# Quantising the down projection's weights behind the last score tile, and another order of work up to the first gate

## The chip, the cores and the metric

One Trainium2 chip, 8 cores. Each core computes one of the 8 sequences by itself, with the same program and the same weights; there is no exchange between cores. The metric is the device time of the slowest core in microseconds (us).

## The reference

Per core: x is 512 x 256 in fp32. Pre-norm attention with 32 heads of 8 columns and a relative position bias, then a pre-norm feed-forward stage whose weights are quantised to three values per group of 64.

```python
def ternary_quant(w, g=64):
    w = w.astype(bfloat16); w_g = w.reshape(-1, g)
    scale = clip(mean(abs(w_g), -1), 1e-8)
    q = clip(round(w_g / scale), -1, 1)
    return w + ((q * scale).reshape(w.shape) - w)

x = x + attention(layernorm(x))            # softmax(q k^T / sqrt(8) + bias) v, then wo
h = layernorm(x)                           # 512 x 256
gate, up = split(h @ ternary_quant(w_gate_up).T)        # 1024 columns each
h = silu(gate) * up
out = x + rms_norm(h) @ ternary_quant(w_proj).T
```

## The kernel before

Everything is written out by hand: each engine has one queue in a fixed order, and semaphores join them.

**Attention.** The 32 heads are taken in 16 units u of two heads. A unit has 8 score tiles T(u, i) of 128 x 512 (TensorE, `scores`, L864). VectorE adds the bias and takes the row maximum of each (L774, `maxima`). GpSimd splits the maxima of a unit in three bf16 parts (`split_max`), TensorE transposes them (M, `max_T`, L871), ScalarE copies them, a DMA puts them in the operands, and TensorE computes the scores again, transposed and shifted by the maximum (S, `shifted`, L886), with the near part of the bias added (N, L896). ScalarE takes exponentials (L815), and TensorE multiplies by the values (V, L917), in fp32.

The score tiles, M and the group sums of the quantisation share three PSUM banks in turn (`bank_of`): a turn waits until the turn three before it has been read.

**The order.** `tensor_order` writes out TensorE's whole list once, from the string `OPENING` and then `ROUND` again and again, a letter for each step: T, S, N, V, M as above and Q for a group sum. One pass of `ROUND` is 16 tiles, two units: a round. VectorE's, ScalarE's and GpSimd's queues follow that list. The round of units 14 and 15 has no tiles left.

**Quantisation** (`quantisation`). The weights come in 12 steps of 128 x 512: steps 0 to 7 are gate and up, 8 to 11 the down projection, two of its eight row blocks j in each. A step b is `magnitudes` (ScalarE: absolute value and sign), `group_sums` (TensorE: Q, four column strips), `scales` (VectorE: from PSUM to bf16), `over_half` (VectorE: the comparison, `OVER_AFTER` = 3 tiles later), and `difference` and `signed` (GpSimd: two operations of 128 x 512 each). Sums 0 to 2 lie in `OPENING`, sums 3 to 11 in the five full rounds, two in each and one in the last.

**Behind the last tile.** VectorE runs `earlier_groups`: the reciprocals of the softmax sums of groups 0 to 5 and the products with them. Groups 6 and 7 don't go through DRAM: TensorE transposes them (L1200, L1207), VectorE normalises (`normalise`, L1070 and L1071), TensorE transposes back (`back_transpose`, L1214), ScalarE copies (L1159). `project` (L1227) is the output projection, two products per tile t of 128 rows (t from 0 to 3), fp32.

**Up to the first gate.** `moments(t)` on VectorE: y = projection + x (L1087), statistics (L1090, L1091), variance (L1093). `layer_root(t)` on GpSimd: the power -0.5 (L1028). `norm(t)` on VectorE: (y - mean) * rstd in fp32 (L1100), the fp16 high part (L1104), the fp16 rest (L1105). `transpose_x(t)` on TensorE: four transpositions of 128 x 128 (L1242). `copy_x(t)` on ScalarE (L1164). `fill(n)` (L1235) is n products of zeros with 512 columns whose result isn't used, before each transposition: `FILLS` = (4, 3, 3).

**Feed-forward.** n = 0 to 15: two halves of 256 rows, eight blocks j in each. `gate_up(n)` is eight products (L1255), `gates(n)` the silu (ScalarE, L1171), `hidden(n)` its product with up (VectorE, L1114), `square(n)` (ScalarE, L1182), `add_squares(n)` (GpSimd), `down(n)` four products in fp32 (L1268). TensorE's order is gate_up(0), gate_up(1), down(0), gate_up(2), down(1), and so on.

Of the kernel before, what the change touches and what calls it, by code (L numbers as in the profile page):

```python
# [64 lines left out]
ROUND = "STNVTTMSNQSTTNVTSNTTSNTSMNTSTQVNTTSTNVTT"  # L65
# [6 lines left out]
MAGS_AT = {(2 + b, 3): b for b in range(STEPS)}  # L72


def tensor_order():
# [6 lines left out]
    def place_in_order(letter):  # L82
        n = done[letter]
# [20 lines left out]
TILES_AHEAD = {b: sum(turn[0] == "tile" for turn in TURNS[:TURN_OF["sum", b, 0]]) for b in range(STEPS)}  # L104
# [38 lines left out]
def build(nc, x, wqk_t, wv_t, wo_t, rel_x, w_gu, w_p, fixed, out):  # L143
    with ExitStack() as ctx:
# [39 lines left out]
        quantise = quantisation(nc, d, sb, sem)  # L184
        projections = project_qkv(nc, d, sb, sem, x, wqk_t, wv_t, wo_t, rel_x, w_gu, w_p, fixed)
# [53 lines left out]
def quantisation(nc, d, sb, sem):  # L239
# [7 lines left out]
    w_dif = sb("w_dif", [P, WB], BF16)  # L247
    signs_ready = sem("signs_ready")
# [3 lines left out]
    hat_ready = d["hat_ready"] = sem("hat_ready")  # L252

# [23 lines left out]
    def scales(dve, b, bank):  # L277
        dve.wait_ge(sums_done, b + 1)
        if b >= 2:
            dve.wait_ge(hat_ready, b - 1)  # L280
        nc.vector.tensor_scalar(w_scale[:, b % 2], ps[:, bank, :], 1.0 / QG, 1e-8, ALU.mult, ALU.max
                                ).then_inc(scale_ready, 1)

    def over_half(dve, b):
        dve.wait_ge(scale_ready, b + 1)
        nc.vector.scalar_tensor_tensor(out=w_over[:, b % 2], in0=w_scale[:, b % 2], scalar=0.5 + 2.0 ** -9,
                                       in1=w_abs[:, b % MAG_BUFS], op0=ALU.mult, op1=ALU.is_lt).then_inc(over_ready, 1)

# [1084 lines left out]
```

## Time and profile before

| | us |
|---|---|
| median of 3 runs | 188.95 (188.57 to 189.25) |
| the profiled execution: time | 188.84 |
| its span, slowest core (core 3) | 187.1 |
| spans of the cores | 184.9 to 187.1 |
| TensorE, VectorE busy | 94%, 76% |
| ScalarE, GpSimd busy | 58%, 57% |
| last tile's maximum begins / first gate product / down(0) | 131.5 / 153.1 / 154.9 |

Times in the profile count from the span's start. PE is TensorE's products, PEld its weight loads, DVE VectorE, ACT ScalarE, POOL GpSimd. The ends of products are modelled and overlap the following product, so the distance between starts is what one costs.

### The profile page before, as it was taken

The numbers are of one execution on the slowest core, as the hardware profiler recorded it, in microseconds if no ns is written. First come the engines' busy times: TensorE is split into PE (matmuls) and PEld (weight loads), VectorE is DVE, ScalarE is ACT, GpSimd is POOL, SyncE is SP. The second block draws the span as 40 slices with busy tenths as digits, with TensorE's granted clock in tenths as the row PEclk, the third lists the DMA queues.
The fourth block names the chain that finished last, engine by engine and source line by source line (L and its number), as shares of the span: only waits on it lengthen the run. The fifth ranks groups of instructions, "written<-read, shape, count | busy, mean of one in ns | idle before, by whom it ended". The sixth has DMA issues, their size and how long they took to land.

```text
span 187.1 us, 5562 instructions; the slowest of 8 cores (184.9 to 187.1 us)
## 1 busy us (share of the span) xinstructions
PE 175.2 (94%) x2193; PEld 91.2 (49%) x2193; DVE 142.7 (76%) x384; ACT 108.8 (58%) x169; POOL 105.9 (57%) x175
## 2 busy tenths in 40 slices
PE   2989999999999999999999999999989999999992
PEld 1754533232445344444444434444433658888881
DVE  1847985888999999999999999999991597123212
ACT  2125213254759869979979799667788134542430
POOL 5630654162358979989899998889400124433341
PEclk9999999999999999999999999999999999999997
DMA  5759433706462331724425343001000000001001
GB/s 122 222 19 160 131 102 109 212 29 176 155 201 71 118 95 31 208 87 103 145 94 153 113 127 121 30 7 66 26 4 0 0 4 0 0 0 60 0 2 56
DMA packets 9099, 15.70 MB, mean 84 GB/s; under 512 B 1544, under 2 KB 5937, under 8 KB 9073
## 3 DMA queue, kind: packets, MB, share of 16 engines
q1 hardware_dynamic: 7697, 11.63, 23.1%
q0 software_dynamic: 944, 3.41, 5.9%
q8 instruction: 17, 0.28, 0.7%
q10 hardware_dynamic: 432, 0.30, 0.7%
q14 instruction: 9, 0.07, 0.1%
HBM read 10.72 MB, written 3.67 MB: 77 GB/s over the span
## 4 chain that ended last, share of the span: by engine, by line
PE 69%; DVE 14%; issue 5%; ACT 4%; DMA 4%; POOL 2%; POOLq 0%; DVEq 0%; ACTq 0%
PE ps L886 11%; PE ps L864 11%; DVE ps L774 9%; PE ps L917 9%; PE ps L1255 7%; PE ps L1268 7%; PE ps L896 4%; PE ps L617 3%; DMA q_op<-max_rows 2%; PE ps L642 2%; ACT probs L815 2%; PE ps L924 2%; PE ps L1227 2%; PE ps L273 2%; PE ps L871 1%
## 5 line engine op out<-in xcount | busy, mean ns | idle before, releaser
L774 DVE CUSTOM_DVE_ANT_0 ps<-ps,toep 128x512 f32<-128x512 f32 x128 | 85.4, 718 | 5.3 <-PE ps L864 4.1
L815 ACT ACTIVATE probs<-ps 128x1024 f32<-128x1024 f32 x64 | 64.9, 1025 | 21.8 <-PE ps L896 21.1
L864 PE MATMUL ps<-k_op,q_op 72*32 72x512 bf16 x480 | 44.0, 381 | 0.2
L886 PE MATMUL ps<-q_op,k_op 123*32 123x512 bf16 x512 | 39.8, 380 | 1.2 <-ACT probs L815 0.7
L917 PE MATMUL ps<-probs,v_st 128*16 128x512 f32 x256 | 33.2, 592 | 0.0
L864 PEld LDWEIGHTS ps<-k_op,q_op 72*32 72x32 bf16 x480 | 12.8, 94 | 22.6 <-DVE row_max L774 11.8
L896 PEld LDWEIGHTS ps<-near_t,hot 96*32 96x32 bf16 x512 | 14.3, 96 | 13.4 <-issue 5.0
L896 PE MATMUL ps<-near_t,hot 96*32 96x160 bf16 (+2 forms) x512 | 20.6, 228 | 0.0
L886 PEld LDWEIGHTS ps<-q_op,k_op 123*32 123x32 bf16 x512 | 13.2, 96 | 13.7 <-issue 4.7
L1114 DVE TENSOR_TENSOR probs<-probs,ps 128x256 f32<-128x256 f32 x16 | 6.7, 420 | 15.3 <-PE ps L1255 13.7
L774 DVE DVE_READ_ACCUMULATOR2_ANT row_max<- 128x1 f32 x128 | 18.3, 143 | 0.0
L1268 PE MATMUL ps<-w_pT,probs 128*128 128x256 f32 x64 | 16.7, 383 | 0.0
L1255 PE MATMUL ps<-xnT,w_guT 128*128 128x256 f16 x128 | 16.4, 273 | 0.0
L1047 POOL TENSOR_TENSOR probs<-probs 128x256 f32<-128x256 f32 x12 | 8.7, 725 | 13.1 <-ACT probs L1182 13.1
L736 POOL CAST max_parts<-row_max 128x8 bf16<-128x8 f32 x16 | 5.4, 337 | 17.9 <-DVE row_max L774 17.8
L1171 ACT ACTIVATE probs<-ps 128x256 f32<-128x256 f32 x16 | 6.2, 385 | 15.5 <-PE ps L1255 15.5
L292 POOL TENSOR_TENSOR w_dif<-w_abs,w_dif 128x512 bf16<-128x512 bf16 x12 | 13.9, 1158 | 0.9
L296 POOL TENSOR_TENSOR w_dif<-w_dif,w_over 128x512 bf16<-128x512 bf16 x12 | 13.9, 1158 | 0.9
L1255 PEld LDWEIGHTS ps<-xnT,w_guT 128*128 128x128 bf16 x128 | 12.4, 98 | 3.5 <-ACT xnT L1164 0.5
L291 POOL TENSOR_TENSOR w_dif<-w_scale,w_abs 128x512 bf16<-128x512 bf16 x12 | 13.9, 1156 | 0.0
L1028 POOL TENSOR_TENSOR rstd<-var_eps,consts 128x1 f32<-128x1 f32 x4 | 2.5, 629 | 19.1 <-DVE var_eps L1093 19.1
L1268 PEld LDWEIGHTS ps<-w_pT,probs 128*128 128x128 f32 x64 | 10.9, 190 | 1.0
(129 smaller groups left out, 241.3 us busy)
## 6 DMA issues: line engine op xcount, KB each, us to landing
q_op<-parts_scr SPq DMA_DIRECT2D x8, 288.0 KB
k_op<-parts_scr SPq DMA_DIRECT2D x24, 96.0 KB
w_raw<-in_w_gu POOLq DMA_DIRECT2D x4, 512.0 KB, 5.9
parts_scr<-split SPq DMA_DIRECT2D x12, 128.0 KB, 3.0
ctx_scr<-ctx_sb SPq DMA_DIRECT2D x6, 256.0 KB, 4.0
w_raw<-in_w_p POOLq DMA_DIRECT2D x2, 512.0 KB, 6.4
wqk<-in_wqk_t SPq DMA_DIRECT2D x2, 384.0 KB, 6.5
x_sb<-in_x SPq DMA_DIRECT2D x2, 256.0 KB, 4.1
```

Of the source, the lines that this page charges most:

```text
L291: chain.link(nc.gpsimd.tensor_tensor(w_dif[:], w_scale[:, b % 2], w_abs[:, b % MAG_BUFS], ALU.subtract))
L292: chain.link(nc.gpsimd.tensor_tensor(w_dif[:], w_abs[:, b % MAG_BUFS], w_dif[:], ALU.add))
L296: chain.link(nc.gpsimd.tensor_tensor(w_dif[:], w_dif[:], w_over[:, b % 2], ALU.mult))
L774: nc.vector.tensor_tensor_reduce(out=ps[:, bank, :], in0=ps[:, bank, :], in1=toep[:, P * qt:P * qt + S][:, ::-1], scale=1.0, scalar=-3.0e3 ...
L815: nc.scalar.activation(probs[:, T * pair + kt], ps[:, bank:bank + 2, :], ACT.Exp).then_inc(exp_done, 1)
L864: last = nc.tensor.matmul(ps[c:c + STRIP, bank_of("tile", u, i), :], q_op[0:QK_ROWS, head, P * qt + c:P * qt + c + STRIP], k_op[0:QK_ROWS, ...
L886: last = nc.tensor.matmul(ps[c:c + STRIP, shift_bank(u, kt) + s, :], k_op[0:ALL_ROWS, head, P * kt + c:P * kt + c + STRIP], q_op[0:ALL_ROW ...
L896: last = nc.tensor.matmul(ps[32 * j:32 * j + 32, shift_bank(u, kt) + s, lo:hi], hot[:], near_t[:, off:off + hi - lo], start=False, stop=Tr ...
L917: last = nc.tensor.matmul(ps[32 * h:32 * h + VW, CTX_BANK, :], v_st[:, kt, GH * g + h, :], probs[:, T * (h // 2) + kt, h % 2, :], start=(k ...
L1047: nc.gpsimd.tensor_tensor(sq_sum, sq_sum, squares[n % 2], ALU.add).then_inc(sq_added, 1)
L1255: last = nc.tensor.matmul(ps[:, banks[n % 2], 0:HALF_S], w_guT[:, i % C, first:first + P], x_T[:, i, cols], start=(i == 0), stop=(i == 2 * ...
L1268: last = nc.tensor.matmul(ps[:, DOWN[half][v], 0:D], hidden_T[n % 3][:, P * v:P * v + P], w_pT[:, j, :], start=(j == 0), stop=(j == NF - 1 ...
```

## The change

Steps 8 to 11 of the quantisation (`LATE`) are moved. `ROUND` has one Q instead of two; a Q of a late step is left out until the sixteenth M is placed, and from there on each letter T stands for a Q. The order is then: M15, S14.1, N14.1, Q8, S14.2, Q9, Q10, N14.2, V6.3, Q11, S14.3 and so on. Q3 to Q7 lie in the five full rounds, one in each. The late steps get buffers of their own in `rest` and `split`, and `magnitudes` other places. On VectorE `scales` 8 to 11 and `over_half` 8 and 9 stand ahead of `earlier_groups`, `over_half` 10 and 11 beside `hidden(0)` and `hidden(1)`. On GpSimd `difference` waits for the scale alone. Steps 8 and 9 and the difference of 10 stand ahead of the roots, the rest between and behind them. down(0), (2), (4) and (6) wait for their step.

Up to the first gate: x of tile 1 is added by TensorE (`add_input`, with the identity), and the statistics of tile 1 are read from PSUM; ScalarE copies that tile to y (`copy_second`). `norm` becomes `centre` (VectorE), `high_of` (ScalarE: the high half) and `low_of` (VectorE). For tiles 0 and 1 the halves are transposed and copied apart (`transpose_half`, `copy_half`); tiles 2 and 3 as before. `c_last` has 128 columns, zero outside the last 64, and the back-transposition fills all rows.

```diff
-ROUND = "STNVTTMSNQSTTNVTSNTTSNTSMNTSTQVNTTSTNVTT"
+ROUND = "STNVTTMSNQSTTNVTSNTTSNTSMNTSTVNTTSTNVTT"
...
-MAGS_AT = {(2 + b, 3): b for b in range(STEPS)}
+MAGS_AT = {at: b for b, at in enumerate(((2, 3), (3, 3), (4, 3), (5, 3), (7, 3), (8, 3), (10, 3), (11, 3),
+                                         (12, 3), (13, 3), (13, 6), (14, 3)))}
+LATE = range(GU_STEPS, STEPS)
...
     def place_in_order(letter):
+        tiles_over = done["M"] == NP
+        if letter == "T" and tiles_over:
+            letter = "Q"
+        elif letter == "Q" and done["Q"] in LATE and not tiles_over:
+            return
...
     def difference(chain, b):
-        chain.eng.wait_ge(over_ready, b + 1)
+        chain.eng.wait_ge(scale_ready, b + 1)
...
+        chain.link(nc.gpsimd.memset(d["c_last"][:], 0.0))
...
+        for b in LATE[:2]:
+            quantise["difference"](chain, b)
+            quantise["signed"](chain, b)
+        quantise["difference"](chain, LATE[2])
         ff["gpsimd"](pool, chain)
...
         for u in range(NP):
             maxima(u)
+        for b in LATE:
+            quantise["scales"](dve, b, bank_of("sum", b, 0))
+        for b in LATE[:2]:
+            quantise["over_half"](dve, b)
         ff["earlier_groups"](dve, chain)
...
-    FILLS = (4, 3, 3)
+    FILLS = ((4, 1), (1, 2), (1,))
...
-        for t in range(T):
-            layer_root(t)
+        layer_root(0)
+        layer_root(1)
+        d["difference"](chain, LATE[3])
+        layer_root(2)
+        layer_root(3)
+        d["signed"](chain, LATE[2])
+        d["signed"](chain, LATE[3])
...
+        def centre(t):
+            dve.wait_ge(y_ready, t + 1)
+            if t >= 2:
+                dve.wait_ge(xs_ready, t - 1)
+            nc.vector.tensor_scalar(yc[:, t % 2], y[:, t, :], mean_var[:, t % 2, 0:1], None, ALU.subtract
+                                    ).then_inc(centred, 1)
+
+        def low_of(t):
+            dve.wait_ge(rstd_ready, t + 1)
+            dve.wait_ge(centred, t + 1)
+            dve.wait_ge(hi_ready, t + 1)
+            nc.vector.scalar_tensor_tensor(out=x_hl[:, t % 2, 1, :], in0=yc[:, t % 2], scalar=rstd[:, t % 2:t % 2 + 1],
+                                           in1=x_hl[:, t % 2, 0, :], op0=ALU.mult, op1=ALU.subtract
+                                           ).then_inc(xs_ready, 1)
...
         moments(0)
         moments(1)
-        norm(0)
-        norm(1)
+        centre(0)
+        centre(1)
+        low_of(0)
+        low_of(1)
         moments(2)
+        centre(2)
         moments(3)
+        centre(3)
+        d["over_half"](dve, LATE[2])
         hidden(0)
-        norm(2)
+        low_of(2)
+        d["over_half"](dve, LATE[3])
         hidden(1)
-        norm(3)
+        low_of(3)
         hidden(2)
...
+        def high_of(t):
+            act.wait_ge(rstd_ready, t + 1)
+            act.wait_ge(centred, t + 1)
+            if t >= 2:
+                act.wait_ge(xt_done, 2 * (t - 1))
+            nc.scalar.activation(x_hl[:, t % 2, 0, :], yc[:, t % 2], ACT.Identity, scale=rstd[:, t % 2:t % 2 + 1]
+                                 ).then_inc(hi_ready, 1)
...
-        copy_x(0)
-        copy_x(1)
+        copy_second()
+        high_of(0)
+        copy_half(0, 0)
+        high_of(1)
+        copy_half(0, 1)
+        copy_half(1, 0)
+        copy_half(1, 1)
         for n in range(N):
             gates(n)
+            if n < UPTO:
+                high_of(UPTO + n)
...
+        def add_input(t):
+
+            nc.tensor.matmul(ps[:, WO[t], 0:D], d["id32"], x_sb[:, t, :], start=False, stop=True).then_inc(wo_done, 1)
...
         project(1, 1)
+        add_input(1)
         back_transpose(1)
         for t in (2, 3):
             for c in range(C):
                 project(t, c)
-        fill(FILLS[0])
-        transpose_x(0)
-        fill(FILLS[1])
-        transpose_x(1)
-        fill(FILLS[2])
+        for t in range(UPTO):
+            for part in range(2):
+                fill(FILLS[t][part])
+                transpose_half(t, part)
+        fill(FILLS[UPTO][0])
         gate_up(0)
```

## Rows read from the trace of the kernel before

**Rows 1.** The page, its first line.

```profile
span 187.1 us, 5562 instructions; the slowest of 8 cores (184.9 to 187.1 us)
```

**Rows 2.** Busy time of each engine in one stretch, a round.

```profile
core 3: us, PE busy (x) PEld busy (x) DVE busy (x) ACT busy (x) POOL busy (x), PEclk, DMA share, GB/s
...
91.40:104.40 13.00, 12.62 (x238) 5.74 (x234) 12.89 (x36) 10.99 (x16) 11.79 (x18) 1.00 0.40 124
```

**Rows 3.** Order of time, VectorE in that round: start, duration, engine, line, operation.

```profile
91.41 0.70 DVE L774 CUSTOM_DVE_ANT_0 ps<-ps,toep 128x512 f32<-128x512 f32 x1
...
97.14 0.69 DVE L281 TENSOR_SCALAR w_scale<-ps 128x512 bf16<-128x512 f32 x1
97.79 0.70 DVE L774 CUSTOM_DVE_ANT_0 ps<-ps,toep 128x512 f32<-128x512 f32 x1
...
99.84 0.69 DVE L286 SCALAR_TENSOR_TENSOR w_over<-w_scale,w_abs 128x512 bf16<-128x512 bf16 x1
100.44 0.69 DVE L774 CUSTOM_DVE_ANT_0 ps<-ps,toep 128x512 f32<-128x512 f32 x1
...
104.44 0.70 DVE L774 CUSTOM_DVE_ANT_0 ps<-ps,toep 128x512 f32<-128x512 f32 x1
```

**Rows 4.** Order of time, VectorE in the last full round.

```profile
123.83 0.70 DVE L774 CUSTOM_DVE_ANT_0 ps<-ps,toep 128x512 f32<-128x512 f32 x1
...
130.26 0.70 DVE L774 CUSTOM_DVE_ANT_0 ps<-ps,toep 128x512 f32<-128x512 f32 x1 [0.43 <-PE ps L864]
```

**Rows 5.** The chain that ended last, in rounds: start, us, what.

```profile
89.93 0.22 PE ps L273 x4
...
97.95 0.14 PE ps L896 x8
...
99.17 0.43 PE ps L886 x8
```

**Rows 6.** Order of time, VectorE behind the last tile.

```profile
132.17 3.35 DVE L1061 RECIPROCAL sums_T<-sums_T 128x512 f32<-128x512 f32 x1
...
139.53 0.68 DVE L1062 TENSOR_TENSOR cT<-cT,sums_T 64x512 f32<-64x512 f32 x1
...
144.09 0.26 DVE L1070 RECIPROCAL over_last<-ps 128x16 f32<-128x16 f32 x1 [3.87 <-PE ps L1200]
```

**Rows 7.** Order of time, TensorE from the last maximum to down(0).

```profile
133.53 0.64 PE L886 MATMUL ps<-q_op,k_op 123*32 123x512 bf16 x8
...
145.23 0.64 PE L1214 MATMUL ps<-id,c_last 128*64 128x128 f32 x4
...
148.03 2.15 PE L1227 MATMUL ps<-wo,cT 128*128 128x256 f32 x8
...
150.88 0.39 PE L1242 MATMUL ps<-id,x_hl 128*128 128x128 f16 x4
...
154.86 1.03 PE L1268 MATMUL ps<-w_pT,probs 128*128 128x256 f32 x4
```

**Rows 8.** Order of time, VectorE up to `hidden(0)`.

```profile
149.53 0.41 DVE L1100 TENSOR_SCALAR ys<-probs,mean_var,rstd 128x256 f32<-128x256 f32 x1
...
151.76 0.42 DVE L1087 TENSOR_TENSOR probs<-ps,x_sb 128x256 f32<-128x256 f32 x1
...
154.25 0.42 DVE L1114 TENSOR_TENSOR probs<-probs,ps 128x256 f32<-128x256 f32 x1
```

**Rows 9.** Order of time, GpSimd and VectorE around one `over_half`.

```profile
63.89 1.16 POOL L296 TENSOR_TENSOR w_dif<-w_dif,w_over 128x512 bf16<-128x512 bf16 x1
...
64.05 1.54 DVE L286 SCALAR_TENSOR_TENSOR w_over<-w_scale,w_abs 128x512 bf16<-128x512 bf16 x1
65.12 1.49 POOL L297 TENSOR_TENSOR w_guT<-w_dif,w_sgn 128x512 bf16<-128x512 bf16 x1
```

**Rows 10.** All `over_half`: count, then ns least, median, most.

```profile
L286 DVE SCALAR_TENSOR_TENSOR w_over<-w_scale,w_abs x12: 685/687/1539, 50.6 to 125.9; 128x512 bf16<-128x512 bf16 x12
```

**Rows 11.** Order of time, ScalarE's first copy of transposed input.

```profile
151.31 0.59 ACT L1164 COPY xnT<-ps 128x512 f16<-128x512 f16 x1 [2.80 <-PE ps L1242]
```

**Rows 12.** Busy time and granted clock in a stretch after TensorE's last product.

```profile
184.50:184.75 0.25, 0.00 (x0) 0.00 (x0) 0.25 (x1) 0.00 (x0) 0.00 (x0) 0.62 0.00 0
```

More of the change, by code:

```diff
@@ L103 @@
 TURN_OF = {turn: n for n, turn in enumerate(TURNS)}
-TILES_AHEAD = {b: sum(turn[0] == "tile" for turn in TURNS[:TURN_OF["sum", b, 0]]) for b in range(STEPS)}
+TILES_AHEAD = {b: sum(turn[0] == "tile" for turn in TURNS[:TURN_OF["sum", b, 0]]) for b in range(GU_STEPS)}
 SUM_AT = {divmod(n, UNIT): b for b, n in TILES_AHEAD.items()}
@@ L184, in build @@
         quantise = quantisation(nc, d, sb, sem)
+        for name in ("difference", "signed", "over_half"):
+            d[name] = quantise[name]
         projections = project_qkv(nc, d, sb, sem, x, wqk_t, wv_t, wo_t, rel_x, w_gu, w_p, fixed)
@@ L252, in quantisation, with magnitude, sign, scale @@
     hat_ready = d["hat_ready"] = sem("hat_ready")
+    def magnitude(b):
+        return rest[:, b - GU_STEPS, 0:WB // 2].bitcast(BF16) if b in LATE else w_abs[:, b % MAG_BUFS]
+    def sign(b):
+        return rest[:, b - GU_STEPS, WB // 2:WB].bitcast(BF16) if b in LATE else w_sgn[:, b % MAG_BUFS]
+    def scale(b):
+        return split[:, b - GU_STEPS, 0, :] if b in LATE else w_scale[:, b % 2]
+    def over(b):
+        return split[:, b - GU_STEPS, 1, :] if b in LATE else w_over[:, b % 2]
+    def rounded(b):
+        return split[:, b - GU_STEPS, 2, :] if b in LATE else w_dif[:]
     def result(b):
@@ L745, in gpsimd @@
                 d["low_parts"](chain, u + 1)
[L746 removed]
+            for b in range(GU_STEPS):
                 if sum_u[b] == u:
                     quantise["difference"](chain, b)
[L749 removed]
                     quantise["signed"](chain, b)
@@ L1070, in normalise @@
             chain.link(nc.vector.reciprocal(over, heads[:, :, HD]))
-            nc.vector.tensor_tensor(c_last[:, first:first + n // GH, group, :].rearrange("p t (h e) -> p t h e", e=HD),
+            nc.vector.tensor_tensor(c_last[:, first:first + n // GH, LAST_PLACE + group, :].rearrange("p t (h e) -> p t h e", e=HD),
                                     heads[:, :, 0:HD].rearrange("p (t h) e -> p t h e", h=GH),
@@ L1235, in fill, with transpose_half @@
                 nc.tensor.matmul(ps[:, FILL_BANK, :], d["idle"][:, 0:P], d["idle"][:], start=True, stop=True)
+        def add_input(t):
+            nc.tensor.matmul(ps[:, WO[t], 0:D], d["id32"], x_sb[:, t, :], start=False, stop=True).then_inc(wo_done, 1)
+        def transpose_half(t, part):
+            pe.wait_ge((hi_ready, xs_ready)[part], t + 1)
+            if t >= 1:
+                pe.wait_ge(xt_copied, part + 1)
+            for c in range(C):
+                last = nc.tensor.transpose(ps[:, (XT, XT_LOW)[part], 0:D // 2].bitcast(F16).rearrange(
+                    "p (j i) -> p j i", i=P)[:, c, :], x_hl[:, t, part, P * c:P * c + P], d["id_16"][:])
+            last.then_inc(xt_done, 1)
         def transpose_x(t):
             pe.wait_ge(xs_ready, t + 1)
-            if t >= 1:
-                pe.wait_ge(xt_copied, t)
+            pe.wait_ge(xt_copied, UPTO + t)
             for j in range(2 * C):
@@ L1261, in down @@
             pe.wait_ge(h_ready, n + 1)
+            if half == 0 and j % 2 == 0:
+                pe.wait_ge(d["hat_ready"], LATE[j // 2] + 1)
             if n == 0:
```

100 lines of the change are left out of this document (59 added, 41 removed).

## The prediction

> **What bounds the kernel now.** I read the page first, then the stretches by busy time, the instructions of one round in order of time, the chain that ended last, and the order around the last tile. All times are of the profiled execution, 188.84 us for a span of 187.1 us [rows 1]; the median of the runs is 188.95, so I add 0.1 at the end.
>
> In a round of 13.0 us VectorE is busy for 12.9 and TensorE for 12.6 [rows 2]: two engines lie within 3% of each other, and whoever frees one meets the other. The order of time shows VectorE without a gap: from one tile at 91.41 to the tile at 97.79 it does eight tiles, one `over_half` and one `scales` in 6.38 us, and the same again in 6.65 us up to 104.44 [rows 3]. A `scales` costs 0.65 (97.14 to 97.79), an `over_half` 0.60 (99.84 to 100.44), so a tile costs (6.38 - 1.25) / 8 = 0.64 us.
>
> Behind the last tile it is the reverse. TensorE goes on with shifted scores and values until 143.4, paced by the exponentials; VectorE has only `earlier_groups`: two reciprocals and two products, 132.17 to 140.21, and then sits idle for 3.87 us until the seventh group arrives at 144.09 [rows 6]. I call that moment X. That idle time is all the room there is for work moved behind the last tile. From X on everything is one chain: TensorE can't go past the first back-transposition before VectorE has normalised, and down(0) starts at 154.86, X + 10.77 [rows 7].
>
> **Part 1, what the rounds save.** The order written out from `ROUND` and `tensor_order` puts sums 4, 6, 8 and 10 in the second place of four rounds and sum 11 in the fifth; afterwards each of these five rounds has one sum (3 to 7). Four steps leave. Each takes 1.25 to 1.39 us from VectorE (0.80 for a `scales` with its wait, 0.60), and 0.22 from TensorE [rows 3, 5]. The trace holds the experiment already: the last round has no second sum, and its eight tiles from 123.83 to 130.26 took 6.43 us instead of 6.65, with VectorE now waiting 0.43 us for TensorE [rows 4]. So that half gives only TensorE's 0.22 back. The following half loses its `over_half`; TensorE is busy for all but 0.4 of a round [rows 2], part of it in this half, so I give it 0.25 of the 0.60. Per step 0.47, four steps **-1.9 us**. Bounds: 1.4 (a quarter less) and 3.4 (0.86 a round: TensorE's 12.6 less its sum and a shorter issue). ScalarE loses two activations and GpSimd four operations of 1.16 us per step, neither the bound there.
>
> **Part 2, what comes behind the last tile.** The four sums don't come at once: they are placed at letters T after the sixteenth maximum. That maximum and shifted scores start at 133.53 [rows 7]; scores 0.43, near part 0.14, then sum 8 (0.22 [rows 5], and 0.2 until it can be read): 134.5. VectorE, free at 132.3, idles until then, because four `scales` and two `over_half` stand in its queue ahead of `earlier_groups`. Then 4 x 0.65 + 2 x 0.60 = 3.8, plus 0.2 because sum 11 stands behind the values product; 138.5. The groups take their 8.04 us [rows 6]: 146.5. X was 144.09, so it comes **2.4 us** late, of which TensorE's own four sums (0.88, some 0.5 of it on its path) are hidden. Bounds: 1.9 (no wait for sum 11, shorter overlaps) to 2.9. Queued behind: `normalise_seventh`, so the back-transpositions, the output projection and everything else.
>
> GpSimd now works on steps 8 to 11 here. One `over_half` that met a GpSimd product took 1.54 instead of 0.69 us: it started 0.16 after that product and ended 0.54 after its end, and the next product took 1.49 instead of 1.16 [rows 9]. Now `over_half(8)` meets the second half of `difference(8)` (+0.3), and both big products of `earlier_groups` fall into a stretch in which GpSimd never rests. Each can wait from nothing to 1.16 us; I take 0.2 each, near the lower end, since a product may also come first: **+0.7** in all, bounds 0 and 2.6. The Trainium skill says the same of the mechanism (GPSIMD Engine Reference, Specifications: the SBUF interfaces are shared, and VectorE instructions with two SBUF inputs contend). By that rule applied to each meeting the sum would be 2.6 here; by the row's usual 0.69 it would be nothing.
>
> **Part 3, X to the first gate and to down(0).** `add_input(1)` puts one more product of fp32 with 256 columns on TensorE, 2.15 / 4 = 0.54 us, as `project` [rows 7]; it takes the addition of tile 1 off VectorE (0.45), which isn't what ends last: before, TensorE finished projecting and then did four fills (0.86) until the transpositions at 150.88, X + 6.79 [rows 7]. The first fill count is still 4. So the first half-transposition comes at X + 6.79 + 0.54 = X + 7.35, although ScalarE has the high half from about X + 5.9 (centre after the two moments at X + 5.4, then one activation of 0.39). ScalarE then starts a copy 0.3 to 0.4 after the transposition (0.43 after four of them [rows 7, 11]), and does copy, `high_of(1)`, copy, copy, copy: at 0.3 to 0.37 each, with the wait for the last transposition, the fourth half is there at X + 9.7. The gate's first two products can go before it, so both gate_up end at about X + 11.3, against X + 10.77: the copies apart earn nothing while the fills and ScalarE's queue of five stand before them. Were the fills hidden, it would be 0.8 earlier than before.
>
> VectorE is later still. `low_of(1)` waits for `high_of(1)`, X + 8.5, with nothing behind it allowed past. Then moments 2 and 3, two times 1.2 (151.76 to 154.17), two new `centre` at 0.38 (a row of the same form has 0.41 [rows 8]), `over_half(10)` 0.60, and only then `hidden(0)`: 8.5 + 0.35 + 2.4 + 0.75 + 0.6 = X + 12.6. Down(0) started 0.61 after `hidden(0)` [rows 7, 8]: X + 13.2, **+2.4 us** (I take 2.3, as centre may be a quicker form). Bounds: +0.5, where only TensorE's and ScalarE's chain counts, and +2.8. Steps 10 and 11 on GpSimd end near X + 17.4; down(4) and down(6) wait for them at about X + 20 and 24, so that wait costs nothing, and the squares, 2 us late, catch up (0.73 of 1.74 us each). `low_of(2)` and `over_half(11)` stand before `hidden(1)` and meet GpSimd's products: 0 to 1.2 us, I take **+0.2**. After down(1) the feed-forward stage is TensorE's, unchanged. Rows of zeros in `c_last` add one memset under 0.6 us early in GpSimd's idle time, and 64 more columns of stationary operand: nothing. No DMA is added or moved.
>
> Sum: -1.9 + 2.4 + 0.7 + 2.3 + 0.2 = +3.7, less 0.1 for rounding of X: 188.84 + 3.6 + 0.1 = **192.5 us**, slower by 1.9%.
>
> **The rivals.**
> - The queue in front of `hidden(0)` is hidden and the shorter chain works: first gate 0.8 earlier, down(0) as well. Then -1.9 + 2.4 + 0.7 - 0.8 = +0.4: 189.3, no change. For it: each term of the new chain is short. Against: the order of VectorE's queue, and that the 4 fills start when the projections end.
> - The rounds are VectorE's alone and give its full 1.39 per step: -5.6. The rest is +5.5; this is under the time before by 0.3% once the rounds give 5.2 and the meetings with GpSimd cost nothing (+4.6): 187.9 to 188.3. For it: VectorE has no gap in a round. Against: the last round's 6.43 us with VectorE waiting. This is the case on the other side.
> - Every meeting of a two-input VectorE operation with GpSimd costs a whole product: 2.6 + 1.2 instead of 0.9, so +2.9: 195.4. For it: the 1.54 us. Against: the median `over_half` took 0.687 us [rows 10], and a meeting can also fall between two products. It is the rule of the Trainium skill named above (GPSIMD Engine Reference, Specifications), taken at its hardest; the trace bears it out for one operation of this form.
> - TensorE's clock falls. After X's delay TensorE stands before the first back-transposition, which starts at X + 1.14 [rows 7], for 1.8 us, and about as long before down(0). On this core the granted clock was 1.00 until 184.5 and at half by 184.75, about 1.1 us after the last product, which products of one column had preceded [rows 12]. Products take twice as long at 1.2 GHz; three us of them at that level cost 3: 195.5. Against: no wait inside the kernel lowered it.
> - The rounds give nothing (the wait moves to ScalarE or a maximum): 194.4.
>
> **How the numbers follow.** My forecast 0.60 (its own range 190.6 to 194.3), the working short chain 0.12, VectorE's rounds 0.10, GpSimd's full price 0.08, the clock 0.05, no gain in the rounds 0.05. A measurement tells about 0.3% (0.6 us) from no change. Faster is 0.10 from the rounds and 0.03 from the short chain if the rounds give a little more; no change 0.08 of the short chain; the rest, 0.79, is slower. The range 189.0 to 195.2 leaves out the faster cases and most of the clock's.
>
> **What the profile after would show.** Rounds of about 12.55 us, VectorE waiting for TensorE in both halves. Behind the last tile, VectorE idle for some 2 us, then four `scales`, and `normalise_seventh` directly after the last product, with no idle time before it. First half-transposition right after four fills; `hidden(0)` 3 us or more after the first gate's products. I am wrong if `normalise_seventh` still waits for TensorE, if `hidden(0)` comes within 11 us of X, or if a round is near 11.7 us.

## The result, and the profile after

| | before | after |
|---|---|---|
| time, median | 189.1 us (188.57 to 191.62, 4 runs) | 194.92 us (194.0 to 198.76, 4 runs) |
| ratio | 1 | 1.0301, 95% interval 1.0245 to 1.0357 |
| profiled execution: time, span | 188.84, 187.1 | 194.0, 192.3 |

The change costs 3%. Medians here and below are over all runs; ratios leave out the executions that were disturbed, so the two can differ, by up to 1.2% (experiment 7).

To find the place I cut the span at the same events in both traces: the start of the last score tile's maximum, X (the first reciprocal of `normalise`), the two back-transpositions, the first transposition of x, the first gate product, `hidden(0)`, down(0), (1), (2) and the end. These are differences between starts, in us, and the median over the 8 cores:

| step | before | after | |
|---|---|---|---|
| start to last tile | 130.39 | 128.63 | -1.76 |
| last tile to X | 12.56 | 15.33 | +2.77 |
| X to back-transposition 0 | 1.14 | 1.09 | -0.05 |
| to back-transposition 1 | 2.22 | 3.88 | +1.66 |
| to the first transposition | 3.43 | 3.64 | +0.21 |
| to the first gate product | 2.22 | 2.11 | -0.11 |
| to `hidden(0)` | 1.16 | 3.09 | +1.93 |
| to down(0) | 0.60 | 0.47 | -0.13 |
| to down(1) | 1.74 | 3.07 | +1.33 |
| to down(2) | 1.96 | 2.07 | +0.11 |
| to the end | 28.54 | 28.53 | -0.01 |

The steps add up to +5.95; the median core's end moved from 186.0 to 191.75, and a step's median needn't come from the same core as the next one's. Everything that counts lies between the last tile and down(1).

The first line of the page after (answers to [rows 1]):

```profile
span 192.3 us, 5580 instructions; the slowest of 8 cores (190.3 to 192.3 us)
```

**The rounds.** Busy time in one round of the kernel after, core 1 (answers to [rows 2]), and then VectorE in that round in order of time, where the same place of two rounds is 83.75 and 96.25 (answers to [rows 3, 4]):

```profile
83.75:96.25 12.50, 12.45 (x238) 5.71 (x234) 11.90 (x36) 9.87 (x14) 7.20 (x13) 1.00 0.39 122
```

```profile
83.75 0.70 DVE L809 CUSTOM_DVE_ANT_0 ps<-ps,toep 128x512 f32<-128x512 f32 x1
...
90.19 0.70 DVE L809 CUSTOM_DVE_ANT_0 ps<-ps,toep 128x512 f32<-128x512 f32 x1 [0.43 <-PE ps L903]
...
96.25 0.70 DVE L809 CUSTOM_DVE_ANT_0 ps<-ps,toep 128x512 f32<-128x512 f32 x1
```

A round went from 13.0 to 12.50 us. VectorE fell from 12.89 busy to 11.90, but TensorE is now busy for 12.45 of 12.50: the round is TensorE's, and VectorE waits for it.

**Behind the last tile.** VectorE of the kernel after, core 1 (answers to [rows 6]; there the reciprocal of L1109 is L1061, and that of L1118 is L1070):

```profile
128.93 0.73 DVE L809 CUSTOM_DVE_ANT_0 ps<-ps,toep 128x512 f32<-128x512 f32 x1
...
132.00 2.78 DVE L312 TENSOR_SCALAR split<-ps 128x512 bf16<-128x512 f32 x4 [2.29 <-PE ps L302]
134.70 1.63 DVE L317 SCALAR_TENSOR_TENSOR split<-split,rest 128x512 bf16<-128x512 bf16 x2
136.24 3.34 DVE L1109 RECIPROCAL sums_T<-sums_T 128x512 f32<-128x512 f32 x1
139.62 0.69 DVE L1110 TENSOR_TENSOR cT<-cT,sums_T 128x512 f32<-128x512 f32 x1
140.23 3.33 DVE L1109 RECIPROCAL sums_T<-sums_T 64x512 f32<-64x512 f32 x1
143.60 0.73 DVE L1110 TENSOR_TENSOR cT<-cT,sums_T 64x512 f32<-64x512 f32 x1
144.25 0.24 DVE L1118 RECIPROCAL over_last<-ps 128x16 f32<-128x16 f32 x1
```

VectorE idles for 2.29 us where it had nothing to wait for before, does 4.24 us of late work (132.00 to 136.24), 8.0 us of `earlier_groups`, and comes to X at 144.25 without an idle time. The 3.87 us of room in [rows 6] are gone, and X comes 2.77 us late on top.

**TensorE behind X**, core 1 (answers to [rows 7]):

```profile
142.64 0.60 PE L1319 MATMUL ps<-wo,cT 128*128 128x256 f32 x2
145.34 0.68 PE L1306 MATMUL ps<-id,c_last 128*128 128x128 f32 x4 [2.10 <-DVE c_last L1119]
...
148.17 1.06 PE L1331 MATMUL ps<-x_sb,id 128*128 128x256 f32 x2
149.03 1.06 PE L1306 MATMUL ps<-id,c_last 128*128 128x128 f32 x4
...
152.01 1.03 PE L1327 MATMUL ps<-idle 128*128 128x512 bf16 x4
152.87 0.28 PE L1338 MATMUL ps<-id,x_hl 128*128 128x128 f16 x2
```

The granted clock is the last column but two in these stretches of the same core:

```profile
145.30:146.50 1.20, 1.12 (x6) 0.74 (x6) 0.23 (x2) 0.37 (x1) 1.12 (x2) 1.00 0.00 0
146.50:147.50 1.00, 0.93 (x3) 0.81 (x4) 0.00 (x0) 0.00 (x0) 0.07 (x1) 0.66 0.00 0
147.50:148.20 0.70, 0.70 (x4) 0.52 (x3) 0.60 (x2) 0.00 (x0) 0.00 (x0) 0.50 0.00 0
148.20:149.00 0.80, 0.80 (x3) 0.65 (x2) 0.59 (x3) 0.00 (x0) 0.00 (x0) 0.50 0.00 0
149.00:150.00 1.00, 1.00 (x6) 0.97 (x5) 0.66 (x3) 0.00 (x0) 0.58 (x1) 0.50 0.00 0
150.00:151.00 1.00, 1.00 (x5) 0.52 (x4) 0.45 (x3) 0.85 (x3) 0.81 (x2) 0.88 0.00 0
```

TensorE stands for 2.10 us before the first back-transposition and runs at 2.4 GHz (1.00) at first; inside the second stretch it is put down to 1.2 GHz (0.50), and it has the full level back inside the last. By these rows it was at the low level for 0.68 + 2.5 + 0.24, about 3.4 us. The two products of `add_input` (L1331) take 1.06 us there. On core 0 the clock stayed at 1.00 although TensorE had waited as long:

```profile
145.06 0.69 PE L1306 MATMUL ps<-id,c_last 128*128 128x128 f32 x4 [2.11 <-DVE c_last L1119]
...
147.22 0.59 PE L1331 MATMUL ps<-x_sb,id 128*128 128x256 f32 x2
147.66 0.61 PE L1306 MATMUL ps<-id,c_last 128*128 128x128 f32 x4
```

From back-transposition 0 to 1 is 2.60 us on core 0 and 3.69 to 3.95 on the seven others. Core 0 also has the shortest span, 190.3.

**VectorE up to hidden(1)**, core 1 (answers to [rows 8]; L1156 is `centre`, L1163 `low_of`, L317 `over_half`, L1173 `hidden`), and GpSimd beside it:

```profile
150.92 1.15 DVE L1156 TENSOR_SCALAR yc<-probs,mean_var 128x256 f32<-128x256 f32 x1 [0.55 <-ACT probs L1230]
151.99 1.44 DVE L1163 SCALAR_TENSOR_TENSOR x_hl<-yc,rstd,x_hl 128x256 f16<-128x256 f32 x1
154.10 0.48 DVE L1163 SCALAR_TENSOR_TENSOR x_hl<-yc,rstd,x_hl 128x256 f16<-128x256 f32 x1 [0.67 <-ACT x_hl L1237]
...
157.47 0.68 DVE L317 SCALAR_TENSOR_TENSOR split<-split,rest 128x512 bf16<-128x512 bf16 x1
158.07 0.41 DVE L1173 TENSOR_TENSOR probs<-probs,ps 128x256 f32<-128x256 f32 x1
158.40 1.27 DVE L1163 SCALAR_TENSOR_TENSOR x_hl<-yc,rstd,x_hl 128x256 f16<-128x256 f32 x1
159.59 1.64 DVE L317 SCALAR_TENSOR_TENSOR split<-split,rest 128x512 bf16<-128x512 bf16 x1
161.15 0.41 DVE L1173 TENSOR_TENSOR probs<-probs,ps 128x256 f32<-128x256 f32 x1
```

```profile
150.76 1.16 POOL L322 TENSOR_TENSOR split<-split,rest 128x512 bf16<-128x512 bf16 x1
152.00 1.15 POOL L323 TENSOR_TENSOR split<-rest,split 128x512 bf16<-128x512 bf16 x1
...
158.23 1.15 POOL L328 TENSOR_TENSOR split<-split 128x512 bf16<-128x512 bf16 x1 [0.27 <-DVE split L317]
159.46 1.22 POOL L329 TENSOR_TENSOR w_pT<-split,rest 128x512 f32<-128x512 bf16 x1
```

`low_of(2)` should take 0.48 and `over_half(11)` 0.68; they take 1.27 and 1.64, each stretched over a GpSimd operation that began just before it. The two GpSimd operations (L328, L329) are `signed(10)`, which waits for `over_half(10)`: the end of `over_half(10)`, begun at 157.47, starts exactly the product that `low_of(2)` meets, and `over_half(11)` meets the next one.

TensorE's waits in the chain of this stretch are two, both for `hidden`:

```profile
158.54 1.13 PE L1376 MATMUL ps<-w_pT,probs 128*128 128x256 f32 x4 [1.44 <-DVE probs L1173]
...
161.61 1.13 PE L1376 MATMUL ps<-w_pT,probs 128*128 128x256 f32 x4 [1.07 <-DVE probs L1173]
```

### The profile page after: what moved, and what is told of

Its sections match the earlier page's. It is cut to its first block and busy times, and to the rows that moved or that the text cites. A ratio compares the mean times of both kernels' runs of the same rounds, so it can differ in the third digit from the quotient of the medians.

```text
span 192.3 us, 5580 instructions; the slowest of 8 cores (190.3 to 192.3 us)
## 1 busy us (share of the span) xinstructions
PE 177.1 (92%) x2194; PEld 93.3 (49%) x2194; DVE 146.8 (76%) x379; ACT 111.0 (58%) x176; POOL 107.0 (56%) x176
## 5 line engine op out<-in xcount | busy, mean ns | idle before, releaser
L809 DVE DVE_READ_ACCUMULATOR2_ANT row_max<- 128x1 f32 x128 | 18.1, 142 | 0.0
L1173 DVE TENSOR_TENSOR probs<-probs,ps 128x256 f32<-128x256 f32 x16 | 6.7, 419 | 14.9 <-PE ps L1361 13.7
L963 PE MATMUL ps<-idle 128*128 128x512 bf16 x33 | 10.9, 386 | 0.0
L329 POOL TENSOR_TENSOR w_guT<-w_dif,w_sgn 128x512 bf16<-128x512 bf16 x8 | 9.9, 1242 | 0.6
L323 POOL TENSOR_TENSOR w_dif<-w_abs,w_dif 128x512 bf16<-128x512 bf16 x8 | 9.3, 1159 | 0.6
L328 POOL TENSOR_TENSOR w_dif<-w_dif,w_over 128x512 bf16<-128x512 bf16 x8 | 9.3, 1158 | 0.6
```

The costliest lines, as they stand in the source:

```text
L323: chain.link(nc.gpsimd.tensor_tensor(rounded(b), magnitude(b), rounded(b), ALU.add))
L328: chain.link(nc.gpsimd.tensor_tensor(rounded(b), rounded(b), over(b), ALU.mult))
L329: nc.gpsimd.tensor_tensor(result(b), rounded(b), sign(b), ALU.mult).then_inc(hat_ready, 1)
L809: nc.vector.tensor_tensor_reduce(out=ps[:, bank, :], in0=ps[:, bank, :], in1=toep[:, P * qt:P * qt + S][:, ::-1], scale=1.0, scalar=-3.0e3 ...
L963: nc.tensor.matmul(ps[:, CTX_BANK, :], d["idle"][:, 0:P], d["idle"][:], start=True, stop=True)
```

## The experiments

Steps below are those of the table above, medians over the cores. The ratio is to the kernel before.

**1. The late steps left out of the kernel after** (e1). The sums, scales, comparisons and GpSimd's operations of steps 8 to 11 are gone, and the down projection's weights are a constant; the new chain stays.

```diff
         if letter == "T" and tiles_over:
-            letter = "Q"
+            return
...
+        chain.link(nc.gpsimd.memset(d["w_pT"][:], 0.01))
-        for b in LATE:
-            quantise["scales"](dve, b, bank_of("sum", b, 0))
-        for b in LATE[:2]:
-            quantise["over_half"](dve, b)
```

> The changed kernel with steps 8 to 11 of the quantisation left out behind their magnitudes (no group sums, scales, comparisons or GpSimd operations for them; the down projection's weights are a constant). Theory, that the moved work delays VectorE behind the last tile and again ahead of hidden(0) and hidden(1), and that TensorE's clock falls because of the first delay: last tile to the first normalisation (X) goes from 15.3 back to 12.6 us, the clock stays at 1.00 on all cores, down(0) to down(1) goes from 3.1 back to 1.7 us, the rounds stay at 12.5 us; about 188.5 us, 6.4 under the changed kernel. Rival, that the new chain to the first gate costs most of it: X to down(0) stays near 14 us, 191 to 192 us.

Measured: median 190.47 us, ratio 0.9996 (0.9961 to 1.0031). Last tile at 128.66, to X 12.55, back-transposition 0 to 1 2.60, gate to `hidden(0)` 2.48, down(0) to (1) 1.84. So the moved work, once the rounds are rid of it, costs 3% by being where it now is; and what is left, rounds 1.7 us shorter, comes out level with before. The new chain eats 1.5 of those 1.7: X to down(0) is 12.20 against 10.77 before, down(0) to (1) 1.84 against 1.74.

**2. The new chain alone** (e2): all 12 steps in the rounds as before, in the kernel after.

```diff
-LATE = range(GU_STEPS, STEPS)
+LATE = range(STEPS, STEPS)
...
-ROUND = "STNVTTMSNQSTTNVTSNTTSNTSMNTSTVNTTSTNVTT"
+ROUND = "STNVTTMSNQSTTNVTSNTTSNTSMNTSTQVNTTSTNVTT"
```

> The new chain to the first gate alone: all 12 steps of the quantisation in the rounds, as in the kernel before. Theory: low_of(1) waits behind four fills, the added product and ScalarE's queue, and two centre operations stand ahead of hidden(0), so X to down(0) is about 12.1 us instead of 10.8, everything else as before: 190.4 us. Rival, that the chain is shorter as meant and only the moved steps spoil it: 9.9 to 10.3 us, 188.3 us.

Measured: 190.65 us, ratio 1.0089 (1.0052 to 1.0125). X to down(0) is 12.20 us against 10.77. The parts: +0.38 for `add_input` (back-transposition 0 to 1, 2.60 against 2.22), -0.04 to the first transposition, -0.11 to the gate, and +1.33 from the gate to `hidden(0)`, 2.49 against 1.16. VectorE's queue before `hidden(0)` is the price, with no late work at all in it. Most of the delay isn't work: in front of `low_of(1)` VectorE stands for 1.75 us, waiting for ScalarE's `high_of(1)` (core 1; L1158 is `low_of`, L1230 `high_of`):

```profile
151.71 0.48 DVE L1158 SCALAR_TENSOR_TENSOR x_hl<-yc,rstd,x_hl 128x256 f16<-128x256 f32 x1 [1.75 <-ACT x_hl L1230]
```

`high_of(1)` stands behind the copy of tile 0's first half in ScalarE's queue, and that copy waits for the transposition behind the fills.

**3. The moved steps alone** (e3): before's chain, after's order.

```diff
-ROUND = "STNVTTMSNQSTTNVTSNTTSNTSMNTSTQVNTTSTNVTT"
+ROUND = "STNVTTMSNQSTTNVTSNTTSNTSMNTSTVNTTSTNVTT"
+LATE = range(GU_STEPS, STEPS)
...
         norm(0)
         norm(1)
         moments(2)
         moments(3)
+        d["over_half"](dve, LATE[2])
         hidden(0)
         norm(2)
+        d["over_half"](dve, LATE[3])
         hidden(1)
```

> The moved steps alone, with the old chain to the first gate (norm on VectorE, one copy for each tile). Theory: rounds -2.0 us, last tile to X +2.8, the comparison ahead of hidden(0) +0.6 and its meetings with GpSimd another +1 before down(1), and some 0.8 for the clock if it falls: 192.3 us. Rival, that without the new chain the moved steps pay for themselves: 188 to 189 us.

Measured: 197.62 us, ratio 1.0437 (1.0367 to 1.0506): a miss, slower than the whole change. But the ratio goes by the slowest core, and a part of it is none of the edit's: in the profiled execution core 6 ends at 196.3 us, and its last tile already began at 132.15, 3.9 us behind the median core's. In its four executions the slowest core ends 1.3 to 3.8 us behind the median one; in the profiled execution of before it was 1.1. By the median core the kernel ends at 192.55 us, 6.55 behind before and 0.8 behind the kernel after. VectorE in this kernel, core 1 (L1143, L1147 and L1148 are the three operations of `norm`):

```profile
150.59 1.24 DVE L1143 TENSOR_SCALAR ys<-probs,mean_var,rstd 128x256 f32<-128x256 f32 x1
151.87 1.19 DVE L1147 CAST x_hl<-ys 128x256 f16<-128x256 f32 x1
...
157.21 1.13 DVE L1147 CAST x_hl<-ys 128x256 f16<-128x256 f32 x1
158.37 1.33 DVE L1148 TENSOR_TENSOR x_hl<-ys,x_hl 128x256 f16<-128x256 f32 x1
```

The old `norm` has three operations where `centre` and `low_of` are two, and each that meets GpSimd is stretched: 0.41 to 1.24, 0.29 to 1.19 and 1.13, 0.42 to 1.33. Down(0) to (1) is 3.78, down(1) to (2) 3.14 against 1.96. The clock falls here too, on all eight cores, after a wait of TensorE of 2.10 us; back-transposition 0 to 1 is 3.20 us against 2.22 without any `add_input`. The two halves of the change aren't additive. From X to down(2) before takes 14.47 us, the new chain alone 16.00, the moved steps alone 20.30, both together 19.41: beside late work on GpSimd the new chain is better than the old by 0.9 us, without it it is worse by 1.5.

**4. The clock held** (e4): eight products of zeros ahead of the first back-transposition.

```diff
+        fill(8, XT)
         back_transpose(0)
```

> The changed kernel with eight more fill products (1.7 us) in TensorE's idle time ahead of the first back-transposition, in a bank that is free there. Theory, that the clock falls in that idle time on seven of eight cores and stretches the products behind it: granted clock 1.00 on all cores, first to second back-transposition 2.7 instead of 3.9 us, total 1.0 to 1.3 us under the changed kernel, 193.7. Rival, that the stretched step is the added product and VectorE alone: no change, 194.9.

Measured: 193.57 us, ratio 1.0212 (1.0162 to 1.0261). Back-transposition 0 to 1 is 2.60 on each of the eight cores, and to the first transposition it is 3.39; TensorE's wait before back-transposition 0 is down to 0.38 us, and the granted clock is 1.00 there (core 1):

```profile
145.00:149.00 4.00, 3.77 (x19) 2.74 (x18) 2.39 (x9) 1.45 (x4) 1.75 (x4) 1.00 0.00 0
```

1.28 and 0.25 us come back, 1.5 in all, and X hasn't moved (15.33). The ratio is 0.0089 lower, 1.7 us; its interval overlaps that of the change by a hair, and the steps carry the verdict.

**5. GpSimd's late operations on 16 of 512 columns** (e5): same instructions, same order, next to no time on GpSimd. The down projection's weights are then for the most part a constant.

```diff
+    def part(ap, b):
+        return ap[:, 0:16] if b in LATE else ap
...
-        chain.link(nc.gpsimd.tensor_tensor(rounded(b), scale(b), magnitude(b), ALU.subtract))
+        chain.link(nc.gpsimd.tensor_tensor(part(rounded(b), b), part(scale(b), b), part(magnitude(b), b), ALU.subtract))
```

> The changed kernel in which GpSimd's four operations of each of steps 8 to 11 work on 16 of 512 columns (the down projection's weights are mostly a constant then). VectorE's and TensorE's instructions are the same. Theory, that VectorE operations with two inputs in SBUF wait for GpSimd's long ones: last tile to X 0.4 us shorter, low_of(2) 0.45 instead of 1.27 us, over_half(11) 0.69 instead of 1.64 us, down(0) to down(1) 1.8 instead of 3.1 us; in all 1.7 to 2 us under the changed kernel, 193.0. Rival, that the order of VectorE's queue alone makes the wait: 194.5 or more.

Measured: 192.21 us, ratio 1.0187 (1.0157 to 1.0218). VectorE, core 1:

```profile
134.50 1.28 DVE L317 SCALAR_TENSOR_TENSOR split<-split,rest 128x512 bf16<-128x512 bf16 x2
...
143.07 0.68 DVE L1114 TENSOR_TENSOR cT<-cT,sums_T 64x512 f32<-64x512 f32 x1
...
156.29 0.48 DVE L1167 SCALAR_TENSOR_TENSOR x_hl<-yc,rstd,x_hl 128x256 f16<-128x256 f32 x1
156.68 0.70 DVE L317 SCALAR_TENSOR_TENSOR split<-split,rest 128x512 bf16<-128x512 bf16 x1
```

Last tile to X is 14.94, 0.39 less: the two `over_half` took 1.28 instead of 1.63, and the two products of `earlier_groups` only 0.00 and 0.05 less, since VectorE's product came first both times and GpSimd waited (1.55 and 1.60 instead of 1.16 in the kernel after). Down(0) to (1) is 1.84, 1.23 less: `low_of(2)` and `over_half(11)` are back at 0.48 and 0.70. The clock fell on two cores only (3 and 4, by the granted clock and the step from one back-transposition to the next); with X at 14.94 us TensorE's wait before back-transposition 0 is 1.72 us instead of 2.10.

**6. hidden(1) ahead of over_half(10)** (e6).

```diff
-        d["over_half"](dve, LATE[2])
         hidden(0)
+        hidden(1)
+        d["over_half"](dve, LATE[2])
         low_of(2)
         d["over_half"](dve, LATE[3])
-        hidden(1)
         low_of(3)
```

> The changed kernel with hidden(0) and hidden(1) ahead of over_half(10), low_of(2) and over_half(11) in VectorE's queue. Theory: hidden(0) comes 0.6 us earlier and down(1) directly behind, but the same 5 us of waiting operations then stand ahead of hidden(2), so the stall moves to down(2): X to down(2) 18.6 instead of 19.2 us, total 0.6 under the changed kernel, 194.3. Rival, that the position was the cost: X to down(2) 17.3, 193.0.

Measured: 194.37 us, ratio 1.0273 (1.0222 to 1.0323). The gate to `hidden(0)` is 2.48 (-0.61) and down(0) to (1) 1.84 (-1.23), but down(1) to (2) 2.67 (+0.60): by down(2) 1.2 us are won, and hardly half of that in the ratio, with intervals that overlap. The stretched operations now stand in front of `hidden(2)`. X to down(2) is 18.1 us by the medians, between the 18.6 of the theory and the 17.3 of the rival: some 0.6 us of the 1.23 came back at down(2), not all of it.

**7. The late sums as soon as the tiles are over** (e7).

```diff
-        tiles_over = done["M"] == NP
+        tiles_over = done["T"] == NP * UNIT
```

> The changed kernel with the four late group sums placed from the last score tile on instead of from the sixteenth maximum on. Theory: VectorE no longer idles for 2.3 us before the four scales, last tile to X 13.1 instead of 15.3 us; TensorE hardly idles before the first back-transposition, so its clock stays at 1.00; together 3.2 to 3.5 us under the changed kernel, 191.5. Rival, that 0.9 us of sums ahead of the sixteenth maximum delay it and the last exponentials by as much, and the clock falls all the same: 193.5.

Measured: 193.22 us, ratio 1.011 (1.0067 to 1.0154). VectorE and then TensorE, core 1:

```profile
128.53 1.89 DVE L312 TENSOR_SCALAR split<-ps 128x512 bf16<-128x512 f32 x3
```

```profile
141.49 0.60 PE L1319 MATMUL ps<-wo,cT 128*128 128x256 f32 x2
142.10 0.68 PE L1306 MATMUL ps<-id,c_last 128*128 128x128 f32 x4
```

Last tile to X is 13.30 us (forecast 13.1), 2.03 less than after and 0.74 more than before. TensorE no longer stands before the back-transposition, and back-transposition 0 to 1 is 2.60 on every core. Sums placed two us earlier take away both the idle time and the fall of the clock: 2.03 + 1.28 + 0.25 = 3.6 us of steps, and 3.6 us by the ratio. The rest of the loss, `hidden(0)` and down(1), is unchanged at 3.09 and 3.07.

**8. Two steps behind the last tile, old chain** (b1), built on the kernel before: steps 10 and 11 alone are moved, their sums at the first and third letter T after the last tile, `scales` and `over_half` of both ahead of `earlier_groups`, GpSimd's operations all ahead of the roots.

```diff
+LATE = range(10, STEPS)
...
+        if letter == "T" and done["T"] == NP * UNIT:
+            over.append(letter)
+            if len(over) - 1 not in (0, 2):
+                return
+            letter = "Q"
...
+        for b in LATE:
+            quantise["scales"](dve, b, bank_of("sum", b, 0))
+            quantise["over_half"](dve, b)
         ff["earlier_groups"](dve, chain)
```

> The kernel before with only two steps moved (10 and 11), in the places where there is room: the second sum is left out in the last three full rounds, the two sums stand directly behind the last tile, VectorE does scales and over_half for both ahead of earlier_groups (2.5 of its 3.9 us of idle time), GpSimd both steps before X. The old chain to the first gate. Theory: two rounds 0.52 us shorter, 0.2 us of it lost to the sums on TensorE, X unchanged relative to TensorE: 0.8 to 1.0 us under the kernel before, ratio 0.995. Rival, that meetings with GpSimd make VectorE late again: ratio 1.000 to 1.005.

Measured: 188.67 us, ratio 0.9982 (0.9948 to 1.0017). One of its six executions, the profiled one, took 440 us, and nothing is read from it. The same kernel was run once more:

> The same kernel as the run with two steps behind the last tile, again, for a profile and more rounds. Theory: the two changed rounds are 0.5 us shorter each, X less TensorE's end unchanged, and what is missing of the 1.0 us is 0.2 to 0.4 us of sums on TensorE ahead of the sixteenth maximum and GpSimd or VectorE reaching into the exponentials; ratio 0.996 to 0.999. Rival: the rounds do not get shorter at all, since the wait moves to a maximum.

Measured: 188.52 us (12 runs), ratio 0.9947 (0.992 to 0.9974). The first run's interval reaches 1.0017, so the gain is one of some tenths of a per cent; still this is the best kernel of all, 3.5% ahead of the one after. VectorE behind its last tile, core 3:

```profile
131.74 0.69 DVE L292 TENSOR_SCALAR w_scale<-ps 128x512 bf16<-128x512 f32 x1
132.46 0.69 DVE L297 SCALAR_TENSOR_TENSOR w_over<-w_scale,w_abs 128x512 bf16<-128x512 bf16 x1
133.07 0.68 DVE L292 TENSOR_SCALAR w_scale<-ps 128x512 bf16<-128x512 f32 x1
133.79 1.22 DVE L297 SCALAR_TENSOR_TENSOR w_over<-w_scale,w_abs 128x512 bf16<-128x512 bf16 x1
...
143.91 0.26 DVE L1088 RECIPROCAL over_last<-ps 128x16 f32<-128x16 f32 x1 [0.84 <-PE ps L1218]
```

The late work fits: VectorE still waits 0.84 us for TensorE at X. Last tile to X is 12.99, the 0.43 being TensorE's two sums (0.22 each); every step from X on is as before. The last tile is 0.63 us earlier. The steps of this execution give -0.2 us, the ratio -1.0; start to last tile varies by over a microsecond from core to core, and more than the sign I don't read from it. In the executions that the ratio rests on, the median core ends 0.7 us earlier than before's.

**9. The high half on ScalarE, one transposition of four, in the kernel before** (b3). Steps all in the rounds; `centre`, `high_of`, `low_of` as in the change; tile 1 added by VectorE; `hidden(0)` ahead of the centres of tiles 2 and 3.

```diff
-    FILLS = (4, 3, 3)
+    FILLS = (4, 1, 3)
...
-        norm(0)
-        norm(1)
+        centre(0)
+        centre(1)
+        low_of(0)
+        low_of(1)
...
         hidden(0)
-        norm(2)
+        centre(2)
+        centre(3)
```

> The kernel before with one thing changed, the layer norm ahead of the first gate: centre on VectorE, high half on ScalarE, low half on VectorE, but with no added product, one transposition and copy for each tile, both moments of tiles 2 and 3 and hidden(0) ahead of the centre of tiles 2 and 3, fills (4, 1, 3). Theory: VectorE does 0.8 instead of 1.1 us for each of tiles 0 and 1 ahead of hidden(0), the second high half comes 0.5 us earlier, X to down(0) 10.2 to 10.4 instead of 10.8 us; ratio 0.997 to 0.998. Rival: the way over ScalarE and back costs what it saves, 10.8 us or more, ratio 1.000 or above.

Measured: 190.53 us, ratio 1.0068 (1.0042 to 1.0094), a miss. The first transposition comes 0.28 us later (3.71 against 3.43): `low_of(0)` waits 0.48 us for ScalarE's high half. The gate to `hidden(0)` is unchanged. The rest of the loss sits at the very end, 29.46 against 28.54 us from down(2): on core 1 the products keep their spacing to the last one, the output's transfer starts at 182.73 instead of 183.09, and the span still ends at 186.2 instead of 185.9. Nothing in the trace shows what fills that time; it stays open.

**10. Both** (b2): 8 and 9 together.

> Both: two steps behind the last tile and the layer norm of the run before. Theory: the two gains add, ratio 0.994 to 0.997. Rival: GpSimd's work behind the last tile meets the new two-input operations and takes it back, ratio 1.000 or above.

Measured: 191.04 us, ratio 1.0105 (1.0068 to 1.0141). Last tile to X 12.99 as in 8, the first transposition 3.71 as in 9, down(2) to the end 29.60. The steps of the two edits add up, and the second only costs. By the median core of the executions in the ratio this kernel ends 0.6 us behind before, as the -0.7 of 8 and the +1.2 of 9 make. The ratio, which goes by the slowest core, is 0.9% above what the two ratios make; why isn't shown.

## Why the prediction was right in sign and 2.4 us short

**The rounds: held.** Forecast -1.9, measured -1.76, and VectorE waits for TensorE (0.43) as forecast. The rival that VectorE gives its full 1.39 a step is refuted by the row of the round: TensorE busy for 12.45 of 12.50. The one that they give nothing is refuted as well. One statement of the forecast is wrong without harm: ScalarE keeps the two activations of each late step in the rounds, since `magnitudes` 8 to 11 stand at units 12 to 14.

**Last tile to X: held in its parts, the meetings slightly too dear.** Forecast 2.4 + 0.7 = +3.1, measured +2.77. Without GpSimd (e5) it is +2.38, the forecast's 2.4. The meetings are 0.39 instead of 0.7: `over_half` pays 0.35 (forecast 0.3), and the two products pay 0.05 (forecast 0.4), as each began before GpSimd's. The idle time of 2.29 us in front of the first `scales` is the largest piece. It isn't a price of the work: e7 takes it away by where the sums stand.

**X to down(0): the mechanism held, the size was 0.3 high.** On core 0, whose clock was steady, it is 12.74 us; before 10.77; so +1.97 for a forecast of +2.3. `add_input` cost 0.38 and not 0.54: its own two products have 0.59 us, the next instruction starts 0.44 after it. The first transposition is at X + 7.08 (forecast 7.35), `hidden(0)` at X + 12.27 (forecast 12.6). e2 splits it: +1.43 from the new chain, the remaining 0.54 is `over_half(10)` less 0.05 from X to back-transposition 0. `low_of(1)` starts at X + 8.37 there (forecast 8.5), behind `high_of(1)`, as forecast. The new fills, half-transpositions and copies together brought the gate 0.15 us nearer (first transposition and gate, -0.04 and -0.11 in e2), little, as forecast. The meetings with GpSimd before the first gate (`centre(1)` 1.15, `low_of(0)` 1.44) cost nothing: without them, in e5, X to down(0) is 12.75 on the cores whose clock held. The rival with a working short chain is refuted by e2.

**Meetings before hidden(1): the first step that failed.** Forecast +0.2 ("0 to 1.2 us"), measured +1.33 on every core. e5 removes GpSimd's share and 1.23 of it goes; the other 0.10 is in e2 too and belongs to the new chain. I took a value near the lower end because the median `over_half` of before was 0.687 [rows 10]. That median is over rounds in which the two queues keep out of each other's way. Here one releases the other: `over_half(10)` releases the GpSimd product, which starts at 158.23, 0.08 us after `over_half(10)` ends (157.47 + 0.68) and 0.17 before `low_of(2)`. They meet each time, with 3.07 us on all eight cores, and not by chance. This is the rival of GpSimd's full price, true here (forecast 1.2) and false behind the last tile (forecast 2.6, measured 0.39). The Trainium skill (SBUF — State Buffer, SBUF: two separate sides) states that the port pair which VectorE and GpSimd share is locked for a whole instruction by whichever starts first. The rows agree: `low_of` 0.48 to 1.27 and `over_half` 0.68 to 1.64 where GpSimd was first, 1.16 to 1.55 and 1.60 on GpSimd where VectorE was. Had I asked who comes first at each meeting instead of averaging, both terms would have come nearer.

**The clock: the second step that failed.** Forecast as a rival with 3 us and a chance of 0.05, "no wait inside the kernel lowered it"; it happened on seven of eight cores. The wait before the back-transposition was forecast at 1.8 us and was 2.10. The median core loses 1.28 + 0.25 = 1.5 us by e4, and core 0 against the median tells the same 1.28 for the first of the two. My price of 3 was twice too high: 3.4 us at half speed lose 1.7. My chance of 0.05 was too low for an idle time that I had put at 1.8 us myself: with 1.72 us (e5) the clock fell on two cores of eight, with 2.10 on seven. Before the change TensorE had no wait there at all, since X waited for its products and not the other way round [rows 6].

Together: -1.76 + 2.77 + 1.97 + 1.33 + 0.11 + 1.5 = +5.9, where the forecast had -1.9 + 3.1 + 2.3 + 0.2 = +3.7. The missing 2.2 are the second meeting (+1.13) and the clock (+1.5), with 0.14 of the rounds and 0.11 before down(2), less the two steps that were 0.33 too dear each. The last 0.2 of the 2.4 lies between these steps of one execution and the median time. That the time lies within the range is luck in part: two terms too dear by 0.66 stood against two that were too cheap by 2.6, and without them it would have been 195.6. 194.9 lies in the range of 189.0 to 195.2, by its upper edge.

What the profile after was to show came: rounds of 12.50 for 12.55, an idle time of 2.29 ahead of four `scales`, `normalise_seventh` without an idle time, the half-transposition right behind four fills, `hidden(0)` 3.09 us after the gate. That VectorE would wait for TensorE in both halves of a round isn't seen: the row at 90.19 waits, the one at 96.25, behind a `scales`, doesn't.

## What to carry to other kernels

An idle time is room only for work that can start when it begins: 3.87 us of room were given 4.24 us of work, and since the work's input came 2.3 us into it, X came 2.77 us late. With the input there at once (e7) it came 0.74 late. For an edit that puts two engines' work on the same memory path, write down for each pair which one starts first and who releases whom; an average over other stages says nothing when one operation is the other's trigger. And before a chain of TensorE's products is delayed, look at how long TensorE then stands: a wait that grows from nothing to 2 us can cost the clock on top of itself.

## What the runs showed of the hardware

- After a wait of 2.10 us TensorE ran on at the high level for 0.5 to 1.5 us, fell to half and stayed there for some 3.4 us (core 1 in the rows above; seven of eight cores in the kernel after). On core 0 a wait of 2.11 left it at 1.00. With waits of about 2.10 the clock fell on eight cores of eight in e3 and on seven in e6; with 1.72 on two in e5; with 0.38 (e4) and with none (e7) on no core. What tells the cores of one kernel apart isn't shown.
- An operation of VectorE with one input tensor is stretched too: `centre` from 0.34 to 1.15, and the plain cast of the old `norm` from 0.29 to 1.19 (e3).
- One activation that scales 256 fp32 columns into fp16 took 0.51 us on ScalarE, a copy of as many from PSUM 0.37. For one tile the new way is 0.34 (`centre`) + 0.51 + 0.48 (`low_of`) = 1.33 us over two engines, the old `norm` 0.41 + 0.29 + 0.43 = 1.13 us on VectorE alone: it takes 0.3 us from VectorE and makes the chain longer, which is how the first transposition came 0.28 later in b3.
- One execution of a kernel that else took 188 us took 440.
